# GpSimd instead of VectorE multiplies the old half's attention sums by the reciprocals, in seven of eight halves

## What was changed

The three multiplications leave VectorE's `value_tables` for a function of their own, `divide`. GpSimd runs them after its six `qlo` subtractions of each half but the last; VectorE keeps them in the last half of the last sequence. GpSimd waits for the same two semaphores as VectorE did. Its loop runs over three sequences instead of four, with the fourth written out behind it.

```diff
-            with pool.Fori(0, B) as i:
+            def queries_rest(i, half):
                 wait = waiter(pool, i)
-                for half in range(2):
-                    for u in range(half * HG, half * HG + HG):
+                for u in range(half * HG, half * HG + HG):
...
+            def divide(i, half):
+                waiter(pool, i)("rel_h_added", (half + 1) * (NHS + 1))
+                pool.wait_ge(s_db, (2 * i + half + 1) * (32 * NPR))
+                for pr in range(NPR):
+                    pool.tensor_tensor(outs[:, pr, 0:L], outs[:, pr, 0:L], rdb[:, pr, :], ALU.mult
+                                       ).then_inc(sg["out_divided"], 1)
+
+            with pool.Fori(0, B - 1) as i:
+                queries_rest(i, 0)
+                divide(i, 0)
+                queries_rest(i, 1)
+                divide(i, 1)
+            queries_rest(B - 1, 0)
+            divide(B - 1, 0)
+            queries_rest(B - 1, 1)
...
@@ VectorE, value_tables @@
-                wait("rel_h_added", (half + 1) * (NHS + 1))
+
+            def divide(i, half):
+
+                waiter(dve, i)("rel_h_added", (half + 1) * (NHS + 1))
                 dve.wait_ge(s_db, (2 * i + half + 1) * (32 * NPR))
                 for pr in range(NPR):
...
```

More of the change, by code:

```diff
@@ L1961, in _ @@
             keep.clear_old(pool)
-            with pool.Fori(0, B) as i:
+            def queries_rest(i, half):
                 wait = waiter(pool, i)
-                for half in range(2):
-                    for u in range(half * HG, half * HG + HG):
[L1967 to L1972, removed]
+                for u in range(half * HG, half * HG + HG):
+                    wait("qhi_ready", u + 1)
+                    if u % HG >= QLO:
+                        wait("scores_ready", (u - QLO + 1) * CH)
+                    pool.tensor_tensor(qlo[0:ONE, u % HG % QLO, :], work[0:ONE, u % HG, 0:L],
+                                       qhi[0:ONE, u % HG, :].bitcast(F32), ALU.subtract
+                                       ).then_inc(sg["qlo_ready"], 1)
+            def divide(i, half):
[12 more added lines that the diff above has]
+            queries_rest(B - 1, 1)
         def query_tokens(side, g, n):
```

## The program it belongs to

```python
attn = jnp.einsum('bhid,bhjd->bhij', q, k) * scale
attn = attn + jnp.einsum('bhid,ijd->bhij', q, rpk) * scale   # rpk = table_v[iv] + table_h[ih]
attn = jax.nn.softmax(attn, axis=-1)
out = jnp.einsum('bhij,bhjd->bhid', attn, v)
out = out + jnp.einsum('bhij,ijd->bhid', attn, rpv)
out = out.transpose(0, 2, 1, 3).reshape(B, N, H * HD)        # H = 12, HD = 64, N = 750
return out @ wproj + bproj
```

## The kernel as it stood

| | before |
|---|---|
| median of 3 runs | 1724.31 us (1723.38 to 1725.91) |
| span of the profiled execution | 1721.1 us |
| PE (TensorE) busy | 1534.4 us, 89% |
| DVE (VectorE) busy | 1190.8 us, 69% |
| ACT (ScalarE) busy | 988.4 us, 57% |
| POOL (GpSimd) busy | 341.2 us, 20% |

### Its profile

One profiled execution on the slowest core, in us unless ns is written; L12 is line 12 of the kernel. 1 busy time (PEld: TensorE's weight loads), 2 busy tenths in 40 slices (PEclk: granted clock), 3 DMA queues, 4 the chain that ended last, 5 costly groups with the idle time before them and its releaser, 6 DMA issues. The chain is left out here.

```text
span 1721.1 us, 32129 instructions
## 1 busy us (share of the span) xinstructions
PE 1534.4 (89%) x10815; PEld 1409.8 (82%) x10816; DVE 1190.8 (69%) x2245; ACT 988.4 (57%) x1777; POOL 341.2 (20%) x499
## 2 busy tenths in 40 slices
PE   5983999937999999899999999999999999848997
PEld 5762999936898898899898899998989889737996
DVE  4887555549775786786787677678677678575443
ACT  5541222226677578578677667667757757562221
POOL 5131566640000000110100010000000010014443
PEclk9985999968999999999999999999999999958999
DMA  8212111164101101100110110110010111091221
GB/s 266 70 51 80 48 57 57 56 142 120 44 11 38 45 11 39 46 11 19 30 44 11 31 45 20 30 44 20 29 45 10 39 35 51 20 291 49 63 58 29
DMA packets 61936, 94.83 MB, mean 55 GB/s; under 512 B 15644, under 2 KB 46511, under 8 KB 61422
## 3 DMA queue, kind: packets, MB, share of 16 engines
q1 hardware_dynamic: 52606, 72.92, 14.7%
q0 software_dynamic: 9200, 20.21, 4.1%
HBM read 72.58 MB, written 21.06 MB: 54 GB/s over the span
## 5 line engine op out<-in xcount | busy, mean ns | idle before, releaser
L2678 DVE TENSOR_REDUCE a_nmx<-a_M 125x1 f32<-125x752 f32 x256 | 240.7, 940 | 129.7 <-PE a_M L2150 128.8
L2500 ACT ACTIVATE a_Phi<-a_S 125x756 fp32r<-125x756 f32 x288 | 231.0, 802 | 156.2 <-PE a_O L2273 146.5
L2803 DVE TENSOR_TENSOR a_Plo<-a_PT,a_Phi 125x756 fp32r<-125x756 f32 x288 | 280.9, 975 | 52.5 <-ACT a_PT L2500 51.7
L1970 POOL TENSOR_TENSOR a_qlo<-a_work,a_qhi 127x750 fp32r<-127x750 f32 x48 | 79.1, 1656 | 996.0 <-PE a_S L2254 509.3
L2500 ACT ACTIVATE a_PT<-a_S 125x756 f32<-125x756 f32 x288 | 230.0, 799 | 0.0
L2254 PE MATMUL a_S<-a_qhi,a_khi 128*125 128x378 f32 x576 | 155.4, 351 | 12.9 <-issue 6.1
L2266 PE MATMUL a_O<-a_Phi,a_vhi 125*128 125x378 f32 x576 | 150.3, 342 | 1.3 <-ACT a_PT L2500 1.3
L2273 PE MATMUL a_O<-a_Plo,a_vhi 125*128 125x378 f32 x576 | 147.5, 337 | 1.0 <-DVE a_Plo L2803 0.9
L2254 PE MATMUL a_S<-a_qhi,a_klo 128*125 128x378 f32 x576 | 146.9, 336 | 0.0
L2254 PE MATMUL a_S<-a_qlo,a_khi 128*125 128x378 f32 x576 | 146.9, 336 | 0.0
L2269 PE MATMUL a_O<-a_Phi,a_vlo 125*64 125x378 f32 x576 | 146.4, 336 | 0.0
(11 more groups left out here) (440 smaller groups left out, 3050.3 us busy)
## 6 DMA issues: line engine op xcount, KB each, us to landing
a_qhi<-a_rdens SPq DMA_DIRECT2D x48, 187.5 KB, 3.4
a_wkv<-a_w4k SPq DMA_DIRECT2D x8, 768.0 KB, 5.1
a_wq<-a_w4q SPq DMA_DIRECT2D x8, 768.0 KB, 6.6
a_wkv<-a_w4v SPq DMA_DIRECT2D x8, 768.0 KB, 5.6
m_w<-in_m_w SPq DMA_DIRECT2D x8, 576.0 KB, 9.3
m_X<-m_xn SPq DMA_DIRECT2D x8, 504.0 KB
m_w<-in_m_w SPq DMA_DIRECT2D x8, 384.0 KB, 6.2
m_w_ahead<-in_m_w SPq DMA_DIRECT2D x8, 384.0 KB, 8.1
```

The costliest lines, as they stand in the source:

```text
L1970: pool.tensor_tensor(qlo[0:ONE, u % HG % QLO, :], work[0:ONE, u % HG, 0:L], qhi[0:ONE, u % HG, :].bitcast(F32), ALU.subtract).then_inc(sg[ ...
L2500: last = nc.scalar.activation(to[:, wd % 2, :].rearrange("p (a l) -> p a l", a=2), psS[wd % 2][0:P, :, 0:HP], ACT.Exp, scale=SCALE)
L2678: v.tensor_reduce(nmx[:, u % 2, c:c + 1], bank[0:P, :, 0:376], AX.XY, ALU.max, negate=True).then_inc(sg["max_ready"], 1)
L2803: v.tensor_tensor(Plo[:, wd % 2, :], PT[:, wd % 2, :], Phi[:, wd % 2, :].bitcast(F32), ALU.subtract).then_inc(sg["exp_rest"], 1)
```

## Timing with the edit

Change in run time: -0.48%.

| | before | after |
|---|---|---|
| median | 1724.31 us | 1715.55 us (1712.61 to 1718.57, 5 runs) |
| ratio after / before | | 0.9952, 95% interval 0.9939 to 0.9964 |
| span of the profiled execution | 1721.1 us | 1715.1 us |
| PE busy | 1534.4 us | 1539.9 us |
| DVE busy | 1190.8 us | 1172.9 us |

The kernel became 8.8 us faster, 0.5%. VectorE lost 18 us of work, 7 times its 2.64 us, and GpSimd gained 33 us. PE busy was 5.5 us longer in this trace although the instructions are the same: more of them ran at a lower clock. In a second trace of each kernel it was the other way round (1540.5 us before, 1535.7 us after), so this isn't the change's doing.

A forecast was written before the change was run, and what follows sets the result against it. VectorE was taken to set the pace at seven boundaries, its 2.64 us of multiplications delaying copies TensorE waits for. 7 x 2.1 = 15 us off 1724.3 gave about 1709.5 us, between 1705 and 1718.

The forecast's parts named there:

- That VectorE's queue bounds the boundary: At seven boundaries between halves VectorE multiplies 2.64 us before its gapless table-row copies; TensorE waits 0.85 and 1.49 us.
- That GpSimd's three multiplications are off the path: At each boundary, three of 1.65 us end near 549.9 us; ScalarE needs them near 552.7, TensorE 553.6 at the earliest.
- That the gain is 2.1 us per boundary, at most 2.34: TensorE gains at most its two waits, 0.85 + 1.49 us, per boundary; a part remains, so 2.1 us was estimated.
- The forecast's own variant of 8 us: Total gain if the last copies on ScalarE or GpSimd held each boundary one more microsecond; no separate chance given.
- That the gain is not taken up later: Between the boundaries TensorE has hardly a wait, so what a boundary loses is not taken up later.
- The strongest way to the other side: GpSimd's multiplications take 9.9 us, VectorE's copies stretch by half; ScalarE starts 1 us later per boundary: 1731 us; slower 0.06.

## Review

### Why the prediction held, and where its sum was off

The main cause: VectorE no longer multiplies for 2.64 us ahead of its copies of the new half's table rows, so at seven boundaries between halves TensorE starts the new values earlier, by 2.55 us where its clock is full. Nearly half of that was lost (7.8 of 17.9 us per run) because TensorE, which now sets the boundary itself, ran part of this stretch at half clock at 10 of 14 boundaries, and that now delays the new values. The kernel took 1715.55 us instead of 1724.31, and 1713.2 against 1723.4 in a second set of runs; 1709.5 was forecast, in a range of 1705 to 1718.

**That VectorE's queue bounds the boundary: right.** TensorE's waits for VectorE's copies, 0.85 and 1.49 us, are gone, and the copies now wait for TensorE (22 times in the run, 11.7 us in all; not once before). With three spare multiplications put back into VectorE's queue the copies began 2.7 us later than in the kernel before, the new values as well, and the kernel took 1745.1 us.

**That GpSimd's three multiplications are off the path: right.** They took 4.72 us, forecast 4.95, and ended at least 2.7 us before ScalarE's first new query rows, the earliest work that needs them; almost 3 us had been forecast. With them cut to two columns each the kernel took 1712.0 us, against 1713.2 with all of them, a difference within the intervals.

**That the gain is 2.1 us per boundary, at most 2.34: the mis-sized term.** The step read "the rest of its work in this stretch is its own", and took that work as of fixed length. The mean gain over two traces of each kernel was 1.4 us. At full clock it was larger than the cap, 2.55 us (the time from TensorE's first relative-value product to its first new-value product, the boundary's head, fell from 18.25 to 15.70 us). From the first table product on, TensorE was busy 7.34 of 9.68 us before and 7.11 of 7.12 us after: the two waits went, and 0.2 us of its busy time with them. What was put at nothing is the clock. In the small products of the head the granted clock fell to half, at 8 of 14 boundaries before and 10 of 14 after, over two traces of each kernel. Before, VectorE's delay covered most of this: at one boundary the first 48 table products took 3.11 us instead of 1.90, and the new values started when they always did; only low stretches of 6.8 us delayed them, by 0.4 to 1.0 us. After, TensorE has no wait left, and a head lasts 1.3 to 1.6 us longer with a low stretch of 3.4 us and 2.5 to 3.1 us longer with one of 6.8 us. The sum from the two traces of each: 7 x 2.55 = 17.9 us of gain at full clock; minus 8.7 us per run that the low boundaries lose after the change (what the 14 heads have over 15.70 us each, halved); plus 0.9 us that they had lost before (over 18.25 us each, halved); 10.1 us. The medians moved by 8.8 and 10.2 us. The forecast's own variant of 8 us, in which copies or GpSimd hold the boundary, came near by luck: neither held it.

**That the gain is not taken up later: right.** The six stretches between one head's end and the next head's start took 712.0 and 710.6 us in all before, 711.5 and 711.5 us after, and the median moved by what the heads gave, within about a microsecond.

**The strongest way to the other side, that the two engines disturb each other: a real mechanism, in the wrong place.** When both multiplied from SBUF at once, VectorE's three took 5.56 us instead of 2.64 and GpSimd's 6.65 instead of 4.72. The change puts GpSimd's beside VectorE's copies from PSUM, and those took 2.7 us for four with or without it. The kernel before had shown it: 32 of VectorE's subtractions from SBUF ran beside a GpSimd subtraction, and these 32 took 1.07 to 1.44 us where the median is 0.94. The Trainium skill, "SBUF — State Buffer", section "Who interferes with whom", says that a VectorE instruction with two SBUF inputs contends with a GpSimd instruction that reads SBUF, and that one with at most one SBUF input, outside the 2-port modes, does not. The traces agree with both: 5.56 us for three multiplications with two such inputs, 2.71 us for four copies with none.

What shows that the clock, and not the copies or GpSimd, takes the missing part: the length of the head follows the granted clock inside one run (15.69 us with 1.00 over the table products, 18.76 us with 0.75); the same lengths appear with GpSimd's work cut away; and with most table products left out in both kernels the gain per boundary was 2.7 us, 19 of the 24 us between the two (1741.6 against 1717.6). Where the other 5 us come from is open; the stretches between the boundaries gave none of them. How often the clock falls was 3 and 5 of 7 before, 6 and 4 after; four traces don't settle whether the change alters that, and nothing was tried to hold the clock up.

### What to carry to other kernels

When a wait for another engine is taken from TensorE's path, look at what the wait was covering: here a stretch of small products partly at half clock cost little or nothing while something slower bounded it, and its full price afterwards. Price the gain at both clocks, with the granted clock of each instance of the stretch, not of one. Work handed from VectorE to GpSimd was free here, where it ran beside VectorE's copies from PSUM and had 2.7 us or more before its reader; beside VectorE's instructions with two SBUF operands it wasn't.

### What the runs showed of the hardware

- The clock of TensorE fell to half during small products without any idle time (0.75 of full in a stretch in which TensorE was busy 8.90 of 8.90 us; nearly all the products are 81 or 84 columns wide with 64 output rows), and not at every pass of the same code: at 18 of 28 boundaries over four traces. In the 6 us before the first small product and in the 6 us after it TensorE was busy 5.97 to 6.00 us at full clock at all 28; where the clock fell, it fell 7.0 to 9.3 us after that product and stayed low for 3.4 or 6.8 us. What separates the passes is open.
- Leaving out most of TensorE's table products made the kernel slower: 1741.6 us against 1723.2, with a granted clock of 0.54 where TensorE was busy 8 of 15 us. The Trainium skill, "TensorE: Matmul & The Clock Gate", section "What's actually happening", says that a monitor sets the clock by how busy the engine has been recently; this trace agrees. The falls of the point above came with TensorE busy throughout, so its busy time in the profile doesn't tell when they come.
- Three multiplications each on VectorE and GpSimd, all on SBUF and at the same time, gave almost nothing over one set after the other: 6.9 us for both, 2.64 and 4.72 us alone.
